# W1's products of rounds two to four as three single passes on operands split by GpSimd

## The edit

GpSimd rounds W1 and each aggregate of rounds two to four to float32r (the high part) and subtracts this from the original (the low part). A product of W1 in these rounds is then three float32r products that accumulate: low W1 by high aggregate, high by high, high W1 by low aggregate. Round one is as before. W1 is split when the first aggregate of round two has been copied, ahead of that aggregate.

```diff
--- before.py
+++ after.py
@@ -178,6 +178,11 @@
         hr = at("hr", 128, [P, Q, HC, NT])
         outT = at("outT", 96, [P, G * NT])
 
+        agg_hi = at("agg_hi", 128, [P, Q, NT], F32R)
+        agg_lo = at("agg_lo", 136, [P, Q, NT], F32R)
+        w1_hi = at("w1_hi", 177, [P, HC, P], F32R)
+        w1_lo = at("w1_lo", 178, [P, HC, P], F32R)
+
         x1_hi = at("x1_hi", 144, [P, G // 2, NT], F32R)
         x1_lo = at("x1_lo", 160, [P, G // 2, NT], F32R)
         ident_r = at("ident_r", 176, [P, P], F32R)
@@ -237,6 +242,8 @@
         ln_step, ln_var, ln_sd, ln_ready = sem("ln_step"), sem("ln_var"), sem("ln_sd"), sem("ln_ready")
         x1_dve, x1_act, x1_pool = sem("x1_dve"), sem("x1_act"), sem("x1_pool")
         agg_done, agg_ready = sem("agg_done"), sem("agg_ready")
+        w1_hi_ready, w1_split = sem("w1_hi_ready"), sem("w1_split")
+        agg_hi_ready, agg_split = sem("agg_hi_ready"), sem("agg_split")
         w1_done, w1_read, st1_done = sem("w1_done"), sem("w1_read"), sem("st1_done")
 
         bn_step, bn_var, bn_sd, bn_ready = sem("bn_step"), sem("bn_var"), sem("bn_sd"), sem("bn_ready")
@@ -406,6 +413,19 @@
                     last = nc.gpsimd.tensor_scalar(x1[:, c, :], x1[:, c, :], lnsm[:, 0, 4, c:c + 1],
                                                    lnsm[:, 0, 7, c:c + 1], ALU.mult, ALU.add)
                 last.then_inc(x1_pool, 1)
+
+
+            pool.wait_ge(agg_ready, Q + 1)
+            nc.gpsimd.tensor_copy(w1_hi[:, :, :], w1T).then_inc(w1_hi_ready, 1)
+            pool.wait_ge(w1_hi_ready, 1)
+            nc.gpsimd.tensor_tensor(w1_lo[:, :, :], w1T, w1_hi[:, :, :].bitcast(F32), ALU.subtract).then_inc(w1_split, 1)
+            for r in range(1, ITERS):
+                for q in range(Q):
+                    pool.wait_ge(agg_ready, r * Q + q + 1)
+                    nc.gpsimd.tensor_copy(agg_hi[:, q, :], aggT[:, q, :]).then_inc(agg_hi_ready, 1)
+                    pool.wait_ge(agg_hi_ready, (r - 1) * Q + q + 1)
+                    nc.gpsimd.tensor_tensor(agg_lo[:, q, :], aggT[:, q, :], agg_hi[:, q, :].bitcast(F32),
+                                            ALU.subtract).then_inc(agg_split, 1)
 
 
             for q in range(Q):
@@ -557,6 +577,19 @@
             for s, k in TURNS[len(AHEAD):]:
                 window_step(s, k)
 
+            def w1_product(r, q, h):
+
+                out = w1_bank(r, q, h)[:, :]
+                if r == 0:
+                    last = nc.tensor.matmul(out, w1T[:, h, :], aggT[:, q, :], start=True, stop=True)
+                else:
+                    pe.wait_ge(w1_split, 1)
+                    pe.wait_ge(agg_split, (r - 1) * Q + q + 1)
+                    nc.tensor.matmul(out, w1_lo[:, h, :], agg_hi[:, q, :], start=True, stop=False)
+                    nc.tensor.matmul(out, w1_hi[:, h, :], agg_hi[:, q, :], start=False, stop=False)
+                    last = nc.tensor.matmul(out, w1_hi[:, h, :], agg_lo[:, q, :], start=False, stop=True)
+                last.then_inc(w1_done, 1)
+
             def aggregate(r, q):
                 pe.wait_ge(*x1_ready(r, q))
                 if r == 0:
@@ -577,8 +610,7 @@
                 for q in (2, 3):
                     before = 0 if q == 3 else q - 1
                     pe.wait_ge(w1_read, (ITERS - 1) * (HC * Q) + HC * before + h + 1)
-                    nc.tensor.matmul(w1_bank(ITERS - 1, q, h)[:, :], w1T[:, h, :], aggT[:, q, :],
-                                     start=True, stop=True).then_inc(w1_done, 1)
+                    w1_product(ITERS - 1, q, h)
 
             def first_product(r, q):
                 if r == 0:
@@ -594,8 +626,7 @@
                             pe.wait_ge(w1_read, HC + h + 1)
                     elif q in (0, 2):
                         pe.wait_ge(w1_read, r * (HC * Q) + HC * (q - 1) + h + 1)
-                    nc.tensor.matmul(w1_bank(r, q, h)[:, :], w1T[:, h, :], aggT[:, q, :],
-                                     start=True, stop=True).then_inc(w1_done, 1)
+                    w1_product(r, q, h)
 
             def first_round():
                 aggregate(0, 0)
```

## What the kernel has to compute

```python
x = layernorm(x + L0(x, adj))        # graph layers and LSTMs over windows; x is 64 x 128 x 128
# L1, with A_hat the normalised adjacency (128 x 128):
agg = einsum('nm,bmd->bnd', A_hat, x).reshape(-1, 128)
h   = relu(batchnorm(agg @ W1.T + b1, g1, be1))     # 256 channels, over all 8192 rows
out = batchnorm(h @ W2.T + b2, g2, be2)
x   = layernorm(x + out)
```

## Baseline

| | |
|---|---|
| median of 3 runs | 422.24 us (422.09 to 423.08) |
| the profiled execution | 423.09 us, span 420.9 us |
| busy over the span | PE 97%, DVE 78%, ACT 69%, POOL 11% |
| 340 to 350 us | PE 9.52, ACT 9.83, DVE 9.43, POOL 0.00 of 10.00 us, granted TensorE clock 1.00 |
| PE L597, 128x512 | two records a product, mean 595 ns |
| PE L655 (W2) starts | 361.83 us |

### Its profile

How to read it: one execution, slowest core, us unless ns; L and a number is a source line. 1 busy time by engine, 2 the same in 40 slices (tenths; PEclk the granted TensorE clock), 3 DMA queues, 4 the chain that set the end, 5 groups by cost and what they waited for, 6 DMA issues and landing times.

```text
span 420.9 us, 5792 instructions
## 1 busy us (share of the span) xinstructions
PE 408.1 (97%) x2082; PEld 329.0 (78%) x2082; DVE 327.3 (78%) x720; ACT 292.3 (69%) x532; POOL 47.2 (11%) x61
## 2 busy tenths in 40 slices
PE   8999999999999999999999999999999999899982
PEld 8999899987777888999998888888777665344782
DVE  4677767678768877877777788879799797597895
ACT  1465566668766867667776655566789988794776
POOL 1830000000000000000000000000470000580400
PEclk9999999999999999999999999999999999999997
DMA  8330210000810000000000000000000000000036
GB/s 295 144 101 1 63 39 2 2 0 0 338 62 2 1 0 2 0 0 2 1 2 0 1 2 0 0 2 0 0 2 2 1 0 2 1 0 0 2 150 249
DMA packets 5931, 15.45 MB, mean 37 GB/s; under 512 B 784, under 2 KB 1296, under 8 KB 5520
## 3 DMA queue, kind: packets, MB, share of 16 engines
q1 hardware_dynamic: 5616, 14.83, 9.6%
q10 hardware_dynamic: 288, 0.26, 0.2%
HBM read 10.90 MB, written 4.19 MB: 36 GB/s over the span
## 4 chain that ended last, share of the span: by engine, by line
PE 61%; DVE 24%; ACT 11%; issue 2%; DMA 1%; DVEq 0%; ACTq 0%
PE bank L437 12%; PE bank L441 12%; PE bank L438 12%; PE bank L447 7%; PE bank L655 7%; PE bank L597 5%; DVE lnst L1289 3%; PE bank L571 3%; DVE cell L1062 2%; DVE hbuf L1075 2%; ACT gg L766 2%; DVE x_res L1096 2%; DVE ynat L986 2%; DVE gi L1060 2%; ACT gi L709 1%
## 5 line engine op out<-in xcount | busy, mean ns | idle before, releaser
L766 ACT ACTIVATE gg<-cell 128x512 f32<-128x512 f32 (+1 forms) x50 | 30.6, 613 | 58.8 <-DVE cell L1062 42.6
L437 PE MATMUL bank<-h_hi,lw_lo 128*128 128x512 f32 (+1 forms) x182 | 70.7, 388 | 0.0
L441 PE MATMUL bank<-h_lo,lw_hi 128*128 128x512 f32 (+1 forms) x182 | 70.6, 388 | 0.0
L438 PE MATMUL bank<-h_hi,lw_hi 128*128 128x512 f32 (+1 forms) x182 | 70.5, 388 | 0.0
L437 PE MATMUL bank<-hs_hi,lw_lo 128*128 128x512 f32 (+1 forms) x128 | 49.6, 388 | 0.2 <-DVE hs_hi L1088 0.2
L709 ACT ACTIVATE gi<-bank,lbias 128x512 f32<-128x512 f32 (+1 forms) x66 | 44.1, 668 | 8.2 <-PE bank L441 6.2
L441 PE MATMUL bank<-hs_lo,lw_hi 128*128 128x512 f32 (+1 forms) x128 | 49.1, 384 | 0.0
L438 PE MATMUL bank<-hs_hi,lw_hi 128*128 128x512 f32 (+1 forms) x128 | 48.9, 382 | 0.0
L709 ACT ACTIVATE go<-bank,lbias 128x512 f32<-128x512 f32 (+1 forms) x66 | 44.6, 676 | 0.0
L709 ACT ACTIVATE gg<-bank,lbias 128x512 f32<-128x512 f32 (+1 forms) x66 | 44.3, 671 | 0.0
L406 POOL TENSOR_SCALAR x<-x,lnsm 128x128 f32<-128x128 f32 x16 | 13.3, 843 | 275.1 <-DVE lnsm L1124 275.1
(11 more groups left out here) (135 smaller groups left out, 795.6 us busy)
## 6 DMA issues: line engine op xcount, KB each, us to landing
x_res<-xs_dram SPq DMA_DIRECT2D x2, 2048.0 KB, 11.0
out_dram<-x SPq DMA_DIRECT2D x16, 256.0 KB, 2.0
xt_in<-xT_dram SPq DMA_DIRECT2D x15, 256.0 KB, 3.5
lw_raw<-lw_dram SPq DMA_DIRECT2D x1, 1536.0 KB, 8.3
mats<-mats_dram SPq DMA_DIRECT2D x1, 384.0 KB, 5.2
lw_raw<-lw_dram SPq DMA_DIRECT2D x1, 256.0 KB, 5.0
xt_in<-xT_dram ACTq DMA_DIRECT2D x1, 192.0 KB, 3.7
mats<-mats_dram SPq DMA_DIRECT2D x1, 192.0 KB, 3.5
```

The source lines that it names most:

```text
L437: nc.tensor.matmul(out, lw_lo[:, wk, cols], hi, start=start, stop=False)
L438: nc.tensor.matmul(out, lw_hi[:, wk, cols], hi, start=False, stop=False)
L441: return nc.tensor.matmul(out, lw_hi[:, wk, cols], lo, start=False, stop=stop)
L766: nc.scalar.activation(gg[:, s, 0:n], cell[:, s, 0:n], ACT.Tanh).then_inc(w.tanh_ready, 1)
```

## Timing with the edit

Change in run time: +0.64%.

The changed kernel took 424.98 us (median of 5 runs, 424.62 to 425.78) against 422.24 us; the ratio is 1.0064, 95% interval 1.0051 to 1.0076. It is 2.7 us slower, where 421.9 was predicted. The profiled span is 423.6 us against 420.9; TensorE's granted clock is 1.00 from 312 to 380 us in both.

A forecast was written before the change was run, and what follows sets the result against it. TensorE was taken as the bound, ScalarE close behind: 4.1 us saved, 1.2 lost in round two, about 2.6 swallowed by ScalarE and the last two splits, so 0.3 faster, 421.9 us. The range was 420.5 to 424.0.

The forecast's parts named there:

- The products' cost: W1's products on TensorE: four fp32 products take 3.44 us, 0.86 each; three single passes take 0.69, saving 0.17 on each of 24.
- The splits' latency: GpSimd's copy and subtraction: 1.9 us a split, 1.1 for W1's; round two's products end at 331.2, 1.2 us lost.
- That little of TensorE's saving would arrive: Of 4.1 us saved on TensorE, about 2.6 swallowed by ScalarE and the last two splits; 0.3 us faster at the end.
- the engine that is never idle: TensorE, from the last LSTM step to the end of W1's products, with ScalarE (9.83 of 10 us busy) close behind.
- the rounds behind win 0.7 us for every four products: Rounds after round two gain 0.7 us per four W1 products; ScalarE has only about 1 us of slack in 12.
- some 0.2 us of gain: What is left of the remaining gain when the last aggregates form; their copies start at 349.84 and end near 351.
- The rival named: GpSimd's splits slower beside VectorE's work or costlier handovers, say 2.5 us a split: 424.0 us; slower overall was given 0.23.
- the sum: Whole kernel: 4.1 us saved, 1.2 lost in round two, about 2.6 swallowed by ScalarE and the last two splits: 0.3 faster.
- the fourth aggregate's first product: In the last round, after the last two splits end at about 352.7 and 354.6: ends at 355.35, before 355.62.

## Looking back

### Why the prediction was wrong

The prediction was 421.9 us with a range to 424.0; the change measured 424.98 against 422.24. The main cause: while GpSimd works on the splits, VectorE's instructions with two operands in SBUF are held until GpSimd's instruction under way has ended. The layer norm's factors, which the last two rounds hang on, are made by a chain of short instructions of this kind. In the changed kernel they grew from 0.18 to up to 1.20 us, the factor chain of round three from 1.91 to 4.63 us and that of round four from 2.28 to 3.46. GpSimd's work alone, with the fp32 products of before and no wait of TensorE's on it, brought the kernel from 422.39 to 426.61 us. The three passes without GpSimd's work brought it to 420.57, and with a DMA of about 2 us as the wait for each split to 421.61, still faster than before.

The Trainium skill, in "SBUF — State Buffer", section "Who interferes with whom", says that a VectorE instruction with two SBUF inputs contends with a GpSimd instruction that reads SBUF, and that whoever issues first has the shared ports for the whole instruction. By that rule the trace agrees: the held instructions end within 0.04 us of GpSimd's, and VectorE's reciprocals and its statistics of 512 columns, with one input, keep their 0.25 and 0.68 us.

Point by point:

- **The products' cost was right.** 0.86 us for a product in fp32 against 0.69 for three passes; passes followed each other by 0.23 us.
- **The splits' latency was right.** 1.9 us a split and 1.1 for W1 were forecast, and the traces have both. The first products of round two were forecast for 327.9 and 329.8 us and started at 328.1 and 330.0. Their end was forecast for 331.2, 1.2 us late, and came at 331.65, 1.7 us late. The last two splits were forecast to end 3.6 us after the last aggregate's copy and ended 3.5 us after it. From that copy to W2's products both kernels take 10.77 us.
- **That little of TensorE's saving would arrive was right.** With three passes and no price, 1.8 of 4.1 us reach the end, since ScalarE and the layer norms are close behind. But the forecast took TensorE for the engine that is never idle; in the kernel before, it waited 0.48 us for an aggregate's copy in round four, and ScalarE was what the work waited for from 340.8 to 346.4 us.
- **The step that failed: "the rounds behind win 0.7 us for every four products", with VectorE's part of a round left at its old durations.** The layer norm was seen as late only by what the transposes ahead of it were late. Instead its own instructions lengthened, by 2.7 us in round three and 1.2 in round four. Where some 0.2 us of gain were expected to be left when the last aggregates form, the last copy came 2.73 us later than before.
- **The step was too large even without the hold.** The forecast went from 1.2 us late after round two's first products to 0.2 early at the last aggregates, so the rounds behind were to win 1.4 us. In the two kernels with three passes and nothing from GpSimd, the way from round three's transposes to round four's factor chain took 8.2 and 8.4 us (8.3 before, 8.4 in the changed kernel), and the way from there to the last aggregate's copy 12.5 in both (12.8 before, 13.3 in the changed kernel): together some 0.4 us at most, as ScalarE is busy throughout round three (5.00 of 5 us from 331 to 336 in both).
- **The rival named had the direction reversed.** It asked what VectorE's work might do to GpSimd's splits. These kept 1.26 to 1.31 us for a subtraction (1.27 before in the splits of `x1`); it was GpSimd that held VectorE. Its time of 424.0 us stood too low as the upper end of the range, and also for its own terms: two microseconds more in round two and over one at the end, on top of 421.9, make about 425.
- **A slip in the sum.** It takes 4.1 us as saved and 1.2 as lost in round two, but the 1.2 already contain the 0.7 saved on that round's first four products. The forecast time does not rest on it: it comes from the fourth aggregate's first product, 355.35 us against 355.62.

With W1 split ahead of time and the third split of rounds two and three put off until the factors were ready, the changed kernel took 423.95 us against 422.53 for the kernel before: 1.4 us lost instead of 2.7, with round four's factor chain at 2.34 us again. Putting off the second split of round two in place of the third made it 425.63, as TensorE then idled for 2.14 us and ran at half its clock for some microseconds.

What stays open is how the loss divides between the hold and the waits. In the changed kernel's own trace the held chains were what TensorE waited for ahead of round three's transposes (0.48 us) and ScalarE in round four (0.54 us); so an estimate from the trace gives the hold some 1.0 us that nothing else would have taken. The kernel with stand-in waits had 1.65 us less of waiting in round two than the changed kernel; an estimate that charges this in full leaves 1.7 us for the hold. No run had the waits in full length without the hold.

### What to carry to other kernels

An engine with nothing to do is not free: before giving work to GpSimd, list the two-operand SBUF instructions of VectorE that will run beside it, short ones on a critical chain first, since each can last as long as a GpSimd instruction (here 0.18 us became 1.20). If the work must go there, place it where VectorE runs statistics or single-operand work, and check that what waits for it does not leave TensorE idle. Smaller pieces shorten the hold but lengthen the work: four pieces instead of one made a split 2.7 us instead of 1.9 and lost more than they gave (428.73 us against 424.98). And before counting what a faster TensorE gives back, look which engine is busy throughout the round: here 4.1 us saved on TensorE were worth 1.8, before any price.

### What the runs showed of the hardware

- A held instruction of VectorE waits for GpSimd's instruction under way and not for the end of GpSimd's work: with GpSimd's instructions of 512 columns it lasts up to 1.20 us and finishes within 0.05 us of the end of one of them, although the next starts less than 0.1 us behind. With GpSimd's pieces of 128 columns no held instruction lasted over 0.39 us.
- TensorE's clock fell in two of the experiments. In one it had been idle for 2.14 us, in the other for 2.50; in both the passes slowed within about a microsecond after it had resumed. The granted clock went to 0.50 (1.2 GHz) and a pass took 0.43 us instead of 0.23, for some 3 us in the one and nearly 7 in the other. The length of the pause alone does not decide it: with GpSimd's work alone TensorE was idle for 2.25 us, and the granted clock was 1.00 before and after. The Trainium skill, in "TensorE: Matmul & The Clock Gate", Part 1, gives 1.2 GHz as the idle level and 2.4 GHz as the busy one; the durations of the passes agree.
- A GpSimd copy to float32r takes 0.61 us for 512 columns, 0.40 for 256 and 0.24 for 128 (0.96 us for four in a row); the subtraction 1.27, 0.73 and 0.42. A part of each does not shrink with the columns.
